# TensorE's tiles without a loop, score banks opened by the scores themselves, layer 3 in column tiles

### Which function is being tuned?

```python
e = jnp.stack([tbl_0[ids[:, 0]], ..., tbl_32[ids[:, 32]]], axis=1)      # 2048 x 33 x 128
row, col = np.triu_indices(33, k=1)
inner = e[:, row] * e[:, col]                                           # 2048 x 528 x 128
fm = jax.nn.relu(jnp.einsum('bpd,ad->bpa', inner, attn_W) + attn_b)
scores = jnp.einsum('ba,bpa->bp', gnn_feature, fm)
attn = jax.nn.softmax(scores, axis=1)
attn_output = jnp.einsum('bp,bpd->bd', attn, inner) * 100.0
h = jnp.concatenate([gnn_feature, attn_output, gnn_feature], axis=1)    # 2048 x 384
h = jnp.maximum(h @ W_top1 + b_top1, 0.0)                               # 512 columns
h = jnp.maximum(h @ W_top2 + b_top2, 0.0)                               # 256 columns
y = h @ W_top3                                                          # 2048 x 1
```

### Which lines change?

TensorE's program has tiles 2 to 14 written out one after the other; the other engines keep their loops. A tile's first score matmuls of each bank are issued with `start=True`, and the zeroing matmuls and their zeros are gone; the wait for the exponentials stays. In layer 3 the 512 samples of a block are four column tiles of 128 samples, with the weights repeated over 32 columns; the eviction reads 128 columns of all partitions, and four stores write the result.

```diff
-        zeros = sb("zeros", [P, HALF], BF16)
+        w3_wide = sb("w3_wide", [P, H2 // P, UNITS])
...
-        y_row = low_flat[0:1, 0:B]
+        y_rows = low_flat[:, 0:B // Q]
...
             sp.wait_ge(tower_taken, len(TOWER))
-            sp.dma_start(y.rearrange("b one -> one b"), y_row).then_inc(y_stored, 16)
-            sp.wait_ge(y_stored, 16)
+            for q in range(Q):
+                sp.dma_start(y.rearrange("(k q b) one -> q k (b one)", q=Q, b=P)[q:q + 1],
+                             y_rows[UNITS * q:UNITS * q + 1].rearrange("one (k b) -> one k b", b=P)
+                             ).then_inc(y_stored, 16)
+            sp.wait_ge(y_stored, 16 * Q)
...
-                    act.activation(y_row[0:1, blk * BLOCK:(blk + 1) * BLOCK], bank[0:1], ACT.Copy
+                    act.activation(y_rows[:, blk * P:(blk + 1) * P], bank[:, 0:P], ACT.Copy
                                    ).then_inc(tower_taken, 1)
...
-            dve.memset(zeros[:], 0.0).then_inc(onehot_made, 1)
...
+            dve.tensor_copy(w3_wide[:], bass.AP(w3_sb[:].tensor, w3_sb[:].offset,
+                                                [w3_sb[:].ap[0], [1, H2 // P], [0, UNITS]])).then_inc(w3_spread, 1)
...
-            def score(n, k):
+            def score(n, k, first=False):
...
-                                             start=False, stop=False, skip_group_check=True)
+                                             start=first and pair == 0, stop=False, skip_group_check=True)
                 last.then_inc(scored, 1)
-
-            def clear_scores(t):
-                positive(pe, exp_ready, t)
-                for h in range(2):
-                    pe.matmul(scores[:, h, 0:HALF], zeros[:, 0:P], zeros[:], start=True, stop=False,
-                              skip_group_check=True)
...
                     if head and k == 1:
-                        clear_scores(t)
+                        positive(pe, exp_ready, t)
                     if not (head and k == 0 and type(t) is int and t == 0):
-                        score(n - 1, 1 - k)
+                        score(n - 1, 1 - k, first=head and k == 1)
...
             pe.wait_ge(onehot_made, ONEHOTS)
-            all_tiles(nc, pe, tile)
+            tile(0, 0, mixes=(False, False), turns=(False, True))
+            tile(1, 1, mixes=(False, True))
+            for t in range(2, TILES - 1):
+                tile(t, t % 2)
+            tile(TILES - 1, 1, turns=(True, False))
             score(ALL_CHUNKS - 1, 1)
...
                 else:
+                    pe.wait_ge(w3_spread, 1)
                     pe.wait_ge(tower_taken, TOWER.index((2, blk, L2 - 1)) + 1)
                     for j in range(L2):
-                        last = pe.matmul(bank[0:1], w3_sb[:, j:j + 1], h2[:, j, :],
-                                         start=(j == 0), stop=(j == L2 - 1))
+                        for q in range(Q):
+                            last = pe.matmul(bank[UNITS * q:UNITS * (q + 1), 0:P], w3_wide[:, j, :],
+                                             h2[:, j, P * q:P * (q + 1)], start=(j == 0), stop=(j == L2 - 1))
                 last.then_inc(tower_ready, 1)
```

More of the change, by code:

```diff
@@ L228, in build @@
         w1_added = sem("w1_added")
+        w3_spread = sem("w3_spread")
         l1_product = sem("l1_product")
@@ L287, in build @@
         G_STEPS = 6
-        ONEHOTS = 2 + Q
+        ONEHOTS = 1 + Q
         block = ctx.enter_context(nc.Block())
```

### What does the profiler show before the change?

The page is one execution under the profiler, slowest core; times in us unless marked ns, Lnnn a source line. Parts: engine busy times, 40 slices in busy tenths (PEclk is TensorE's granted clock), DMA queues, the critical chain, the costliest instruction groups (busy, mean ns, idle before and its releaser), DMA issues.

```text
span 2355.7 us, 103152 instructions
## 1 busy us (share of the span) xinstructions
PE 2306.4 (98%) x42298; PEld 1342.2 (57%) x42298; DVE 2153.3 (91%) x2078; ACT 1717.0 (73%) x2603; POOL 1078.9 (46%) x538
## 2 busy tenths in 40 slices
PE   6989999999999999999999999999999999999999
PEld 2545555555555555555555555555555555555553
DVE  4979999999899999999999999999999999999984
ACT  2767777777777777777777777777777777777763
POOL 7878828174470826528082461817447082000000
PEclk8989999999999999999999999999999999999999
DMA  5123222131222313223221322214122231211103
GB/s 189 45 71 103 61 82 76 39 111 44 87 74 68 81 41 104 57 77 83 68 76 48 99 53 84 74 38 112 44 89 72 68 83 39 86 38 66 43 16 90
DMA packets 236627, 169.54 MB, mean 72 GB/s; under 512 B 86305, under 2 KB 217889, under 8 KB 235425
## 3 DMA queue, kind: packets, MB, share of 16 engines
q1 hardware_dynamic: 219298, 128.51, 18.3%
q0 software_dynamic: 16896, 34.64, 5.9%
HBM read 115.88 MB, written 47.19 MB: 69 GB/s over the span
## 4 chain that ended last, share of the span: by engine, by line
PE 95%; POOL 3%; issue 1%; DMA 1%; DVE 0%; ACT 0%; SPq 0%; POOLq 0%; ACTq 0%; DVEq 0%
PE raw L756 75%; PE scores L768 10%; PE raw L734 3%; POOL x_b L414 3%; PE raw L721 2%; PE raw L864 1%; PE raw L828 1%; PE raw L860 1%; PE raw L819 0%; PE raw L869 0%; PE raw L722 0%; DMA high<-in_r_gnn_feature 0%; PE scores L776 0%; DMA x_b<-in_tbl,ids_sb 0%; PE raw L814 0%
## 5 line engine op out<-in xcount | busy, mean ns | idle before, releaser
L756 PE MATMUL raw<-products,attn_wt 128*32 128x264 f32 x32768 | 1857.9, 387 | 16.1 <-issue 8.9
L756 PEld LDWEIGHTS raw<-products,attn_wt 128*32 128x32 f32 x32768 | 1069.7, 110 | 781.0 <-issue 22.4
L414 POOL DMA_INDIRECT x_b<-in_tbl,ids_sb x528 | 1073.0, 2032 | 881.3 <-DMA ids_sb<-in_ids 723.3
L592 DVE TENSOR_TENSOR products<-xt 128x2112 f32 (+1 forms) x512 | 1203.2, 2350 | 12.1 <-PE raw L756 7.0
L458 ACT ACTIVATE high<-raw,g_shift,g_size 128x528 f32<-128x528 f32 x1024 | 810.8, 792 | 289.9 <-PE raw L756 276.8
L458 ACT ACTIVATE low<-raw,bias 128x528 f32<-128x528 f32 x1024 | 717.9, 701 | 253.3 <-PE raw L756 249.8
L610 DVE SCALAR_TENSOR_TENSOR high<-low,g_low,high 128x528 f32<-128x528 f32 x1024 | 747.5, 761 | 91.3 <-ACT high L458 86.8
L768 PE MATMUL scores<-high,sign_col 128*32 128x264 f32 x4096 | 256.1, 391 | 1.9 <-DVE high L610 1.9
L768 PEld LDWEIGHTS scores<-high,sign_col 128*32 128x32 f32 x4096 | 120.9, 110 | 85.4 <-issue 7.3
L653 DVE TENSOR_REDUCE ao<-mixed 128x512 f32 (+1 forms) x128 | 88.1, 688 | 20.2 <-DVE mixed L649 13.0
L734 PEld LDWEIGHTS raw<-w_rows,x_mix 64*64 64x64 f32 x3936 | 68.6, 134 | 54.1 <-issue 54.1
(11 more groups left out here) (59 smaller groups left out, 284.2 us busy)
## 6 DMA issues: line engine op xcount, KB each, us to landing
x_mix<-x_scratch SPq DMA_DIRECT2D x128, 256.0 KB
x_turn<-x_scratch SPq DMA_DIRECT2D x120, 256.0 KB, 2.8
x_scratch<-x_b SPq DMA_DIRECT2D x32, 896.0 KB, 5.0
x_b<-in_tbl,ids_sb POOLq DMA_INDIRECT x528, 4.3
weights_scratch<-folded SPq DMA_DIRECT2D x16, 512.0 KB
w_rows<-weights_scratch SPq DMA_DIRECT2D x64, 128.0 KB
x_scratch<-x_b SPq DMA_DIRECT2D x16, 256.0 KB
layer_scratch<-xt SPq DMA_DIRECT2D x1, 3072.0 KB, 8.8
```

The source lines that it names most:

```text
L414: pool.indirect_dma_start(x_b[:, f, :], None, tables[f], bass.IndirectOffsetOnAxis(ap=ids_sb[:, f:f + 1], axis=0)).then_inc(gathered[part] ...
L592: dve.tensor_tensor(products[parity][:].rearrange("p (q s i) -> p q s i", q=Q, i=F), left, right, ALU.mult).then_inc(products_ready, 1)
L756: last = pe.matmul(raw[UNITS * q:UNITS * (q + 1), at_ring + c, 0:HALF], attn_wt[:, UNITS * w:UNITS * (w + 1)], products[j][:, at:at + HALF ...
```

### What were the times without the change?

| | before |
|---|---|
| median of 3 runs | 2353.77 us (2350.36 to 2355.38) |
| profiled execution, its own time | 2357.49 us |
| its span | 2355.7 us |
| TensorE matmul busy | 2306.4 us (98%) |
| TensorE weight load busy | 1342.2 us (57%) |
| VectorE busy | 2153.3 us (91%) |
| ScalarE busy | 1717.0 us (73%) |
| chain that ended last, by engine | TensorE 95%, GpSimd 3%, issue 1%, DMA 1% |
| instructions fetched by DMA | 5.70 MB on one queue, 0.70 MB on another |

### Did it help?

Change in run time: -1.0%.

The kernel after takes 2329.14 us (median of 4 runs, 2328.07 to 2335.89) against 2353.57 us (4 runs, 2350.36 to 2355.38): 24.4 us less, ratio 0.9896 with a 95% interval of 0.9869 to 0.9924.

What follows compares the result with a forecast made beforehand. TensorE, with 95% of the chain of waits, was taken to bound the kernel; loop 8 + zeroing matmuls 5 + layer 3 1.5 = 14.5 us off 2353.77 us gave 2339 us, range 2332 to 2348 us.

Steps and rivals of the forecast that it cites:

- TensorE bounds the kernel, so what is taken from it comes off the end.: From the first tile on, time removed from TensorE inside the tiles shortens the kernel, while VectorE has about 9% to spare.
- Writing out the loop is worth 8 of the 8.9 us in which TensorE waited for its own issue.: In TensorE's loop over pairs of tiles, eight issue waits total 8.9 us, longest 2.60 us; about 8 us come off.
- The loop's price is a constant.: For TensorE's loop over tiles, the prediction gave one figure from the listed waits, about 8 of 8.9 us.
- Straight code is fetched as smoothly as the loop.: In TensorE's written-out tiles, straight code should fetch no more than before, since the loop's bodies are already streamed as instructions.
- The way to the other side: 13 written-out tiles fetched less smoothly, about 25 us added, giving about 2372 us; slower by over 0.2%: 0.05.
- Taking out the zeroing matmuls gives 5 us.: At each tile's opening on TensorE, a zeroing pair costs 0.33 us; sixteen tiles give 5.3 us, taken as 5 us.
- Layer 3 in column tiles gives 1.5 us.: In the tower, last layer 3 some 1.3 us shorter, copy 0.3 us; three more store issues return 0.1 to 0.3 each.

### Why the prediction missed its range

The main cause of the measured gain is the end of each pass of TensorE's loop, where the branch back to the start waits until a 16 KB transfer of instructions has come. With the tiles alone written out the kernel took 2344.0 us against 2359.5 us, 15.5 us less; with the loop put back into the finished kernel the time was 2361.6 us, the same as before the change (ratio 0.9993, 0.9975 to 1.0011), where the finished kernel took 2336.6 us on the same chip. The other two parts of the change, the zeroing matmuls and layer 3, bring no gain that can be timed while the loop stays.

- **TensorE bounds the kernel, so what is taken from it comes off the end.** Right. It has 95% of the chain of waits before and after, and VectorE, 93% busy after, kept up.
- **Writing out the loop is worth 8 of the 8.9 us in which TensorE waited for its own issue.** This is the step that failed. The mechanism was right; the term was mis-sized: the loop's ends cost 15.2 us in the profiled execution. The waits list holds idle time alone. Behind two of the ends, each with 2.60 us of idle time, TensorE's clock fell to 1.2 GHz for 3.41 us: 128 matmuls took 9.02 us there, against 7.30 us just before the end. That is 1.7 us twice, in time counted as busy. The remaining 2.9 us (15.2 - 8.9 - 3.4) stand mostly beside the cheaper ends, because the list understates each break: matched start by start with a tile inside a pass, the matmuls at the second end come 0.55, 0.22 and 0.61 us late, 1.38 of its 1.42 us, where the list has 0.36 and 0.23 us of idle time. A measure of whole tiles would have had all of it: 142.9 us over an end, 138.4 us inside a pass, both readable before the change.
- **The loop's price is a constant.** Assumed without saying so, and wrong. In the one profile before a jump back cost 1.42 to 4.50 us. With the two other parts of the change in and the loop kept, the six ends cost 24.3 us in the profiled execution, 9.1 us more, which hides what the other parts gain, 5.7 us. With four tiles a pass three ends cost 12.0 us.
- **Straight code is fetched as smoothly as the loop.** Right: 334 transfers of 16 KB instead of 348, and no wait for issue. The way to the other side, a wait of 2.6 us in each written-out tile and some 25 us more, did not come.
- **Taking out the zeroing matmuls gives 5 us.** Right: a tile inside a pass or in straight code takes 138.12 to 138.17 us in every program without them and 138.43 to 138.46 us in every one with them, some 0.31 us a tile, 5.0 us for sixteen.
- **Layer 3 in column tiles gives 1.5 us.** Near in size by luck, as two errors offset each other. TensorE gained 2.8 to 3.0 us in the tower, 1.2 us of it at the last block and the rest before it, where the forecast expected almost nothing. The four stores gave back 2.0 us, more than the 0.3 to 0.9 us that were allowed for three more issues (the four took 2.70 us, the single one 0.33 us); 0.8 to 0.9 us are left.
- **The range of 2332 to 2348 us.** With 15.2 us for the loop the forecast's own sum is 2332 us, the lower edge; the measured 2329 us lie below that, and what the range left out is the first tile's wait for the rows of the last field. This wait was 11.6 us in the profile before and 4.3 us in the one after, but 12.8 us when the same kernel ran again and 14.2 us with layer 3 alone put back. It follows the gathers of the second tile's rows, whose instructions kept GpSimd busy for 71.8, 64.2, 73.0 and 73.7 us in these four executions, while the first tile's took 31.4 to 31.7 us; in all eight profiles the two rise together, from 64.2 and 4.3 us to 75.3 and 15.5 us. So part of the miss is the luck of the executions: the four runs of the finished kernel in the first measurement lie 7.8 us apart (2328.1 to 2335.9 us). Measured again later, the finished kernel took 2336.6 us, inside the range, but the kernel before took 2362.0 us then: the gains are 24.4 and 25.4 us, and 14.5 us was the forecast.

Two of these gathers in the profile before (start, us), one of the first tile and one of the second:

```profile
41.77 0.94 POOL L414 DMA_INDIRECT x_b<-in_tbl,ids_sb  x1 [0.30 <-issue]
...
97.34 3.66 POOL L414 DMA_INDIRECT x_b<-in_tbl,ids_sb  x1 [0.30 <-issue]
```

The first 33 take 0.94 to 1.15 us each with VectorE 44% busy, the next 33 0.94 to 3.66 us beside an almost always busy VectorE. The long ones stand beside VectorE's products: of all 528 gathers in this profile 411 overlap a product, and 266 of them take over 1.7 us; of the 117 that overlap none, none does. Why one execution has more of them than another is not shown. The Trainium skill, in SBUF — State Buffer under SBUF: two separate sides, says that GpSimd is locked out of the ports that it shares with VectorE, and cannot write the descriptors of its DMAs, while VectorE runs an operation in a two-port mode. The trace fits that as far as it goes; whether the products run in such a mode, no run here shows.

### What carries over to other kernels?

Price a loop by the time of a whole unit of work across its ends against one inside a pass, not by the waits list, which leaves out the clock that falls behind an idle stretch. Where a loop's body is fetched anew in each pass, as here (348 transfers with the loop, 334 without), the loop's argument `hint_back_edge=True` is worth having (32.9 us without, 14.3 us with it, for five jumps back), and writing the body out is worth more, since the code is fetched either way. A small edit inside such a loop can be lost in its ends, as some 5.7 us were here: judge it with the tiles written out. And before setting a range, see how far the longest wait of the profile differs between executions.

### What did the runs show of the hardware that was not expected?

- A jump back cost 1.4 to 5.5 us with the hint and 6.2 to 6.9 us without; the taken branch itself lasted 1.17 to 4.67 us and 5.18 to 5.49 us. The Trainium skill, in Advanced Engine Details and Errata under Control Flow Timing, gives about 108 ns for a compare and branch. The trace comes near that for TensorE's branch that leaves the loop, 0.08 to 0.09 us, and for the branches of the loops on VectorE, ScalarE and SyncE, 0.05 to 0.09 us; TensorE's taken ones lasted 11 to 51 times that, and there the measurement decides.
- Instructions came in transfers of 16,384 bytes, one every 6.5 us inside a pass of 280 us. The Trainium skill, in Advanced Engine Details and Errata under ISA Cache, gives 128 KB for TensorE and lines of 16 KB or 256 instructions. The transfers agree with the line: by that section of the Trainium skill a pass of two tiles, about 11,000 instructions in TensorE's queue, would be some 43 lines (an estimate from the page), and 280 us at one transfer every 6.5 us are 43.
- The clock fell to 1.2 GHz for 3.41 us behind the two ends with 2.60 us of idle time in the kernel before, behind jumps with 2.79 and 2.87 us in the kernel with the loop put back but not behind those with 2.67, 2.75 and 2.99 us, and behind both jumps with four tiles a pass (3.08 and 3.64 us). In the kernel without the hint it fell at all five jumps (4.06 to 4.36 us), for 6.83 us at three of them and 3.41 us at two. So of seven gaps of 2.60 to 2.99 us four were followed by a fall of the clock and three were not.
- What makes the transfer at the end of a pass start about 1 us before the branch at some ends, and 1.2 us after it at others of the same program, was not tried and stays open.
